# A selective-scan and FFN layer on eight cores: weight preparation moved to the second chunk, and one cast split in sixteen

**Trace summary.** One profiled execution on the slowest core, in us unless ns is written; L12 is line 12 of the kernel. 1 busy time (PEld: TensorE's weight loads), 2 busy tenths in 40 slices (PEclk: granted clock), 3 DMA queues, 4 the chain that ended last, 5 costly groups with the idle time before them and its releaser, 6 DMA issues.

```text
span 4251.8 us, 54816 instructions; the slowest of 8 cores (4227.6 to 4251.8 us)
## 1 busy us (share of the span) xinstructions
PE 2828.2 (67%) x11792; PEld 1076.3 (25%) x11792; DVE 3601.6 (85%) x3636; ACT 2491.5 (59%) x3348; POOL 2643.1 (62%) x2354
## 2 busy tenths in 40 slices
PE   3737557326647447567767588775758877795969
PEld 1202113002113113122322133332213333242424
DVE  1158888759999899989999899999999999999931
ACT  3366876746776665746566564656666464655632
POOL 1036565646676776767876677787668777565610
PEclk8958669558779558668978799887879988897989
DMA  9555446564334643373423445542344526353545
GB/s 179 149 167 154 136 143 194 147 128 137 125 120 155 153 124 119 126 232 109 152 85 116 149 124 193 178 153 84 111 154 130 187 86 201 108 158 127 165 135 159
DMA packets 245315, 611.53 MB, mean 144 GB/s; under 512 B 23904, under 2 KB 122688, under 8 KB 236672
## 3 DMA queue, kind: packets, MB, share of 16 engines
q1 hardware_dynamic: 238464, 579.40, 43.3%
q0 software_dynamic: 6528, 28.62, 4.5%
HBM read 499.96 MB, written 140.77 MB: 151 GB/s over the span
## 4 chain that ended last, share of the span: by engine, by line
PE 29%; issue 24%; DVE 19%; ACT 15%; DMA 8%; SPq 3%; POOL 2%; DVEq 1%; ACTq 0%; POOLq 0%
DVE b_h L1060 10%; PE ps_w L1231 9%; ACT ps_dA L780 6%; DVE r_bt L1024 4%; PE ps_w L1245 4%; PE ps_w L1205 4%; PE ps_w L1145 3%; PE ps_y L1274 3%; PE ps_w L1139 3%; DMA r_w<-wout_bf 2%; POOL r_tmp L1330 2%; ACT b_s L687 1%; ACT b_u L683 1%; SPq L380 1%; DMA b_x<-w1T 1%
## 5 line engine op out<-in xcount | busy, mean ns | idle before, releaser
L1330 POOL TENSOR_TENSOR r_tmp<-b_h,b_C 128x1024 bf16<-128x1024 f32 (+1 forms) x1280 | 2224.5, 1738 | 954.4 <-DVE r_bt L1024 879.0
L1060 DVE TENSOR_TENSOR_SCAN b_h<-ps_dA,st_h,r_bt 128x1024 f32<-128x1024 f32 (+1 forms) x1280 | 2455.3, 1918 | 121.9 <-ACT ps_dA L780 100.6
L780 ACT ACTIVATE ps_dA<-r_g,c_A 128x1024 f32<-128x1024 bf16 (+1 forms) x1280 | 1206.8, 944 | 776.3 <-DVE b_h L1060 765.1
L1274 PE MATMUL ps_y<-r_tmp,c_eye 128*128 128x512 bf16 x2048 | 801.3, 461 | 831.6 <-POOL r_tmp L1330 688.8
L1024 DVE TENSOR_TENSOR r_bt<-r_g,b_B 128x1024 bf16<-128x1024 bf16 (+1 forms) x1280 | 753.7, 589 | 11.3 <-DMA b_B<-bc_hbm 11.0
L1326 POOL COPY st_h<-b_h 128x1 f32<-128x1 f32 x1024 | 394.7, 385 | 413.6 <-DMA b_C<-bc_hbm 194.5
L1274 PEld LDWEIGHTS ps_y<-r_tmp,c_eye 128*128 128x128 bf16 x2048 | 181.7, 101 | 1292.7 <-issue 1189.0
L1231 PE MATMUL ps_w<-b_t,r_w 128*128 128x512 bf16 x2048 | 488.7, 390 | 18.6 <-ACT b_t L733 18.4
L1245 PE MATMUL ps_w<-b_u,r_w 128*128 128x512 bf16 x2048 | 475.1, 382 | 0.0
L1139 PE MATMUL ps_w<-b_u,r_w 128*128 128x512 bf16 x896 | 228.1, 400 | 78.2 <-DVE b_s L903 71.9
L1231 PEld LDWEIGHTS ps_w<-b_t,r_w 128*128 128x128 bf16 x2048 | 203.9, 100 | 275.7 <-issue 48.1
(11 more groups left out here) (158 smaller groups left out, 2594.5 us busy)
## 6 DMA issues: line engine op xcount, KB each, us to landing
r_w<-w2q_bf SPq DMA_DIRECT2D x144, 512.0 KB, 4.1
r_w<-win_bf SPq DMA_DIRECT2D x112, 640.0 KB, 4.8
r_w<-w1q_bf SPq DMA_DIRECT2D x128, 512.0 KB, 3.8
r_g<-g_hbm SPq DMA_DIRECT2D x48, 1024.0 KB, 6.1
g_hbm<-b_u SPq DMA_DIRECT2D x128, 256.0 KB, 2.4
r_w<-wout_bf SPq DMA_DIRECT2D x64, 512.0 KB, 4.5
b_u<-xs SPq DMA_DIRECT2D x32, 512.0 KB, 7.7
g_hbm<-b_s SPq DMA_DIRECT2D x128, 128.0 KB, 4.0
```

The costliest lines, as they stand in the source:

```text
L780: act.activation(ps_dA[u % 2][:, 0:t], r_g[j % 2][:, 0:t], AF.Exp, scale=c_A[:, g * NS + n:g * NS + n + 1]).then_inc(s_dA, 1)
L1060: dve.tensor_tensor_scan(r_h[u % 3][:, 0:t], ps_dA[u % 2][:, 0:t], r_bt[u % 3][:, 0:t], st_h[:, col:col + 1], op0=OP.mult, op1=OP.add).the ...
L1274: mm = pe.matmul(ps_y[:, hh * 512:(hh + 1) * 512], c_eye[:], r_tmp[v % 4][:, hh * 512:(hh + 1) * 512], start=(n == 0), stop=False)
L1330: pool.tensor_tensor(r_tmp[v % 4][:, 0:t], r_h[v % 3][:, 0:t], b_C16[:, o:o + t], OP.mult).then_inc(s_tmp, 1)
```

**Timings so far.**

| | us |
|---|---|
| median of 3 runs | 4360.82 (4324.55 to 4434.13) |
| profiled execution, its own time | 4253.37 |
| its span on the slowest core | 4251.8 (all cores 4227.6 to 4251.8) |
| busy of that span: VectorE, GpSimd | 3601.6 (85%), 2643.1 (62%) |
| busy: TensorE matmul, ScalarE | 2828.2 (67%), 2491.5 (59%) |
| VectorE busy in 300 to 800 us | 427.80 of 500 |
| VectorE busy in 840 to 860, 860 to 880, 880 to 900 us | 9.98, 8.22, 0.00 of 20 each |
| share of the DMA engines in those three | 1.11, 1.02, 0.89 |
| VectorE busy in 1000 to 1400 us | 379.16 of 400 |

**Computes.**

```python
mod = (_silu(L0_c) @ L0_wmod).reshape(8, 6, 1, -1)     # sa, ca, ga, sb, cb, gb
h = _layernorm(x) * (1 + ca) + sa
x = x + ga * attn(h)
h = _layernorm(x) * (1 + cb) + sb
x = x + gb * ffn(h)

# attn
proj = layernorm(h) @ W_in + b_in;  u, res = split(proj)
u = silu(causal_conv4(u) + conv_b)
dt, Bm, Cm = split(u @ W_x)
delta = softplus(dt @ W_dt + b_dt);  A = -exp(A_log)
h_t = exp(delta_t * A) * h_{t-1} + (delta_t * u_t) * B_t     # 16 states per channel
y_t = sum_n h_t[n] * C_t[n]
attn = ((y + u * D) * silu(res)) @ W_out + b_out + h

# ffn: weights, biases and activations clipped and rounded to 8 bits
q(w, frac) = clip(round(w * 2**frac), -128, 127) / 2**frac
ffn = q(relu(q(q(x, 4) @ q(w1, 6).T + q(b1, 6), 4)), 4) @ q(w2, 6).T + q(b2, 6)
```

**Modification.**

- The 64 weight pieces start at unit 240 (GU - 16) instead of 0 and follow each other every four units instead of seven; the clip and the second rounding come one unit after the first rounding instead of two.
- The cast of W_out to bf16, one GpSimd transfer at unit 256, becomes sixteen transfers of 1024 columns, one every 16 units from unit 256; `out` of section 0 waits for all.
- The two `in` phases of the first stretch are dealt out over 258 units instead of over 234 with 22 free units behind them.
- The load of a group's rows waits for the stores of that group's own rows and not for those of all 16 groups; the stores of u have four semaphores for it.

```diff
-STRETCHES = [(GU - 22, [("in", 1), ("in", 2)]), (22, []),
-             (3 * GU, [("in", 3), ("in", 4), ("mod", 1), ...]),
+STRETCHES = [(GU + 2, [("in", 1), ("in", 2)]),
+             (3 * GU - 2, [("in", 3), ("in", 4), ("mod", 1), ...]),
              (10, []), (GU - 10, [("out", 5), ("out", 6)])]
...
-PIECE_UNITS = 7
+PIECE_FIRST = GU - 16
+PIECE_UNITS = 4
+
+
+def piece_turn(u):
+
+    return divmod(u - PIECE_FIRST, PIECE_UNITS) if u >= PIECE_FIRST else (-1, -1)
...
-            if g == 0:
-                n = FIRST[c] + LENGTH[c] // SEC
-                sp.wait_ge(s_sust, 64 * n)
-                for k in range(2):
-                    sp.wait_ge(s_srst[k], 16 * 8 * n)
-                    sp.wait_ge(s_dlst[k], 16 * 4 * n)
-                    sp.wait_ge(s_dust[k], 16 * 4 * n)
+            s = FIRST[c] + LENGTH[c] // SEC - 1
+            sp.wait_ge(s_sust[g // 4], 16 * (s + 1))
+            sp.wait_ge(s_srst[g % 2], 16 * (8 * s + g // 2 + 1))
+            sp.wait_ge(s_dlst[g // 2 % 2], 16 * (4 * s + g // 4 + 1))
+            sp.wait_ge(s_dust[g // 2 % 2], 16 * (4 * s + g // 4 + 1))
...
-            k, r = divmod(u, PIECE_UNITS)
-            if k < len(PIECES):
+            k, r = piece_turn(u)
+            if 0 <= k < len(PIECES):
                 if r == 2:
                     act.wait_ge(s_pl, 16 * (k + 1))
                     act.activation(pr_f, pr_f, AF.Identity, scale=64.0, bias=c_magic[:]).then_inc(s_pa, 1)
-                if r == 4:
+                if r == 3:
...
-            if k < len(PIECES) and r == 4:
+            if 0 <= k < len(PIECES) and r == 3:
                 dve.wait_ge(s_pa, k + 1)
...
-            if u == GU:
-                pool.dma_start(out=wout_bf, in_=W_out).then_inc(s_wo, 16)
+            if GU <= u < 2 * GU and (u - GU) % 16 == 0:
+                k = (u - GU) // 16
+                pool.dma_start(out=wout_bf[:, k * 1024:(k + 1) * 1024], in_=W_out[:, k * 1024:(k + 1) * 1024]
+                               ).then_inc(s_wo, 16)
```

More of the change, by code:

```diff
@@ L47 @@
 PROLOGUE = [("mod", 0), ("in", 0)]
-STRETCHES = [(GU - 22, [("in", 1), ("in", 2)]), (22, []),
-             (3 * GU, [("in", 3), ("in", 4), ("mod", 1), ("in", 5), ("rs", 0), ("out", 0), ("in", 6),
-                       ("out", 1), ("out", 2), ("in", 7), ("out", 3), ("out", 4)]),
+STRETCHES = [(GU + 2, [("in", 1), ("in", 2)]),
+             (3 * GU - 2, [("in", 3), ("in", 4), ("mod", 1), ("in", 5), ("rs", 0), ("out", 0),
+                                            ("in", 6), ("out", 1), ("out", 2), ("in", 7), ("out", 3), ("out", 4)]),
              (10, []), (GU - 10, [("out", 5), ("out", 6)])]
@@ L276, in build_program @@
     s_srst = [sem(f"s_srst{i}") for i in range(2)]
-    s_sust = sem("s_sust")
+    s_sust = [sem(f"s_sust{i}") for i in range(4)]
     s_xd = sem("s_xd")
@@ L349, in wait_r1_free @@
             eng.wait_ge(s_du, 8 * (b[1] + 1))
-            eng.wait_ge(s_sust, 64 * (b[1] + 1))
+            for q in range(4):
+                eng.wait_ge(s_sust[q], 16 * (b[1] + 1))
         else:
@@ L402, in inp @@
                              in_=r1[:, 4 * j * SEC:(4 * j + 4) * SEC].rearrange("p (g t) -> p g t", t=SEC)
-                             ).then_inc(s_sust, 16)
+                             ).then_inc(s_sust[j], 16)
             if i == 87:
@@ L434, in outp @@
                 if s == 0:
-                    sp.wait_ge(s_wo, 16)
+                    sp.wait_ge(s_wo, 16 * 16)
                 for k in range(2):
```

**Forecast.** The longest in-order engine was taken to set each stretch's pace: VectorE in the second chunk, VectorE with waits on its partners in the first. Terms -45 - 55 + 35 = -65 us gave 4296 us, range 4235 to 4345 us.

**After the run.** Slower: a run takes 1.6% more time than it did.

The changed kernel is slower. Ten timed runs give a median of 4340.27 us (4307.31 to 4435.31) against 4290.52 us (4248.69 to 4434.13) for ten of the kernel before; the ratio of the comparable runs is 1.0161, 95% interval 1.0103 to 1.022. In some executions of either kernel the cores of one die ran at a lower granted clock and took longer; both medians hold such executions, and the ratio leaves them out but for one of the changed kernel (4368.80 us), without which it would be 1.014. The profiled execution's span on the slowest core is 4312.6 us against 4251.8 us.

What follows compares the result with a forecast made beforehand.

Steps and rivals of the forecast that it cites:

- The boundary into the second chunk: At the second chunk's start, sixteen W_out pieces should not block the x loads so long: 45 us of roughly 55 gained.
- The first chunk without its pieces: First chunk loses 33 weight pieces, 23.0 us of VectorE work and 47.4 us of its waits: 55 us gained.
- The second chunk with 37 more pieces: Second chunk, VectorE nearly full: 37 clips of 0.69 us with almost no wait, 25 us, plus 10 us stalls: +35 us.
- The forecast's own case for a loss: First chunk returns only 23 us, boundary stays congested, second chunk's pieces stall for transfers, 75 us more: about 4380 us.
- That a group's load now waits only for the stores of its own rows: Row loads: waits for single rows change nothing, as the stores are old by then.

**Why the prediction was wrong.**

Forecast was 4296 us, a gain of 65 us or 1.5%; measured was a loss, ratio 1.0161 (1.0103 to 1.022). That the median, 4340.27 us, falls into the forecast's range of 4235 to 4345 us is luck: the range was built on 4360.82 us for the kernel before, a median of three executions, where ten gave 4290.52 us. The main cause: the change also brought the clip of a weight piece on VectorE from two units behind that piece's first rounding on ScalarE to one (a unit is one turn of the scan), and this made VectorE, which is the pace of the second chunk, stand idle before the clips of 52 pieces for 136.7 us in all, where 23 pieces had cost it 4.1 us on the same core. With the first rounding moved one unit ahead and all else as changed, that idle time fell to 24.5 us and the 224 units from unit 288 to 512 from 986.4 to 890.9 us; with the rounding merely moved ahead of the dense step (the share of projection work dealt to the unit) in its own unit it fell to 44.4 us and the kernel took 4232.06 us, 0.9933 (0.99 to 0.9967) of the kernel before. In the kernel before, clip and second rounding one unit earlier and nothing else cost 60 us on core 2, and about 70 us in the whole kernel's time (4326.37 us against 4254.88 and 4256.99 us).

Point by point:

- **The boundary into the second chunk, forecast -45 us: the mechanism right, the size too large.** The claim was that the single W_out cast holds up the x loads behind which ScalarE and the scan wait. With the cast in sixteen the x loads landed in 10.4 us instead of 47.4, and units 256 to 288 took 32 us less (core 6; 21 to 33 us less over all cores). With the single cast put back into the changed kernel the loads took 48.0 us and these units 40 us more. So the cast is worth 32 to 42 us over the cores, and something else in the change takes a part of it back there. Cast and x loads go out through different issuing engines, and yet in that run their times to land were nearly equal on six of eight cores, as 48.6 and 48.0 us on core 6; on the other two the loads landed sooner, after 35.2 and 30.2 us against 46.8 and 47.0 us for the cast. By the Trainium skill, "DMA: Bandwidth & Descriptors" ("Issuing engines are not separate DMA queues"), whatever engine starts them, transfers end up on the same 16 DMA engines and interleave. The trace agrees: loads from one issuing engine were held up by a cast from another.
- **The first chunk without its pieces, forecast -55 us: right.** Units 0 to 256 took 62 us less on core 6 (607.3 to 545.5; 62 to 86 us less over all cores). Of VectorE's time 23.0 us of clips went (25.8 to 2.8) and 40.8 us of its waits before them (58.4 to 17.6), 64 us together, so hardly any of these waits came back elsewhere. The projection work was spread a little more evenly at the same time; its share was not tried.
- **The second chunk with 37 more pieces, forecast +35 us: wrong, and this is the step that failed.** Measured were +163 us in units 288 to 512 on core 6. The count was a little off: 37 pieces lay in the first chunk and four stayed, so 33 moved, 29 of them into these units (23 to 52). That makes the term smaller, not larger. The cost of a clip was taken with "almost no wait" from the kernel before, where the clip stood two units behind the rounding. That wait belongs to the distance at which it was measured, and the change altered the distance. Of the 163 us about 95 went away with one more unit of distance (986.4 to 890.9 us).
- **What is left, 68 us,** is about twice the +35 us forecast even so. It goes with the pieces at twice the density and with the parts of the change that were not tried apart, the loads' new waits and the dealing out of the projection work. By the traces of core 6, with the rounding one unit earlier, 19.5 us are clip work (37.2 against 17.7) and 20.4 us idle time before the clip (24.5 against 4.1). ScalarE waited 45.2 us for the pieces' transfers against 3.0 before, which may feed the rest; no run took the transfers alone away, so this split is read, not shown. The sixteen casts are not in it: with the single cast put back these units took as long (981.6 against 986.4 us).
- **The forecast's own case for a loss, about 4380 us, named the place but not the cause.** It had the boundary stay congested and the first chunk give back only 23 us, and neither came; and it had the pieces stall in the second chunk for their transfers, +75 us. In the changed kernel ScalarE waited for the transfers 6.8 us in all; the wait of VectorE was for ScalarE's turn.
- **That a group's load now waits only for the stores of its own rows was forecast to change nothing: not tested by itself.** With it in place units 0 to 256 and the boundary were faster.

What had been there to read: the diff moves the clip from `r == 4` to `r == 3` with the rounding at `r == 2`, and the program puts the rounding behind `decay` and the unit's dense step on ScalarE. VectorE does the clip ahead of its own injection and scan. So the clip of unit u needs all of ScalarE's unit u - 1, and that unit's last read of a bank needs TensorE, for which VectorE has only just freed the bank.

**What to carry to other kernels.**

When work is handed between in-order engines, count the turns between producer and consumer, and what stands ahead of the producer in its engine's order; a duration from a row may be carried to a new place, but its wait may not. A small side task should be issued right behind what its engine must do first in a turn, and ahead of anything that waits for other engines: here that was worth about 2% (1.014 to 1.016 of the kernel before became 0.993) at no cost in work. A large transfer that nobody needs soon is best issued in pieces over time, so that a small urgent one is not held up for the whole of it (here 48.0 against 10.4 us to land).

**What had not been expected.**

The 1.14 us rounding cost VectorE 2.6 us per piece and not 1.14; in one wait of 4.14 us that was followed instruction by instruction, VectorE freed a bank of TensorE's results at 1336.5 us, TensorE filled it, ScalarE read it at 1338.9 us and only then rounded, at 1339.4 us, so VectorE's own last instruction had started the loop it then waited for. The stalls also showed on TensorE: in units 288 to 512 of core 6 the mean of the 128x512 matmuls of the u projection was 402 ns before, 472 ns in the changed kernel and 420 ns with the rounding one unit earlier, and the granted clock was 0.74, 0.68 and 0.72. Stall and lower clock came and went together, so a part of the 95 us may be slower matmuls that the stalls brought with them; no run took it apart.
